# An attention block and a gated MLP: last bias, weight sums and one-column products in other places

## The diff under test

- The one-column products with `norm2_b` go from the second step of the second half to steps 2, 3 and 5 of the first (four, four and eight products, each seen as two instructions), from two halves of `fc1_w` loaded for them (512 KB each). They add on top of what the bank holds (`start=False`).
- The low parts of both MLP weights are made by VectorE, behind `low_of_gated` in step -2; before, VectorE made `wf1_lo` and GpSimd `wf2_lo` early in that step.
- `fc2_b` is no longer added to the residual by GpSimd (8 operations of 128 x 1024) but to the loaded `y` in the last runs, by GpSimd in halves (16 operations of 128 x 512).
- `late_sums` and `check_late` of the steps after 0 go from behind `gate` to behind `y_out`, at the head of the step, and the last ones one step later. The loads of the first residuals are issued a little later in their step.

```diff
-LATE_SUMS = {0: 0, 2: 1, 4: 2, 5: 3}
-LATE_CHECKED = {1: 0, 3: 1, 5: 2, 6: 3}
+LATE_SUMS = {0: 0, 2: 1, 4: 2, 6: 3}
+LATE_CHECKED = {1: 0, 3: 1, 5: 2, 7: 3}
-LAST_CHECKS = (5, 6)
+LAST_CHECKS = (5, 7)
...
# SyncE
+            def load_w1_half(n):
+                sp.wait_ge(s["bits_max"], 2)
+                sp.wait_ge(s["offsets"], n + 1)
+                sp.dma_start(w1_half[:], t["w_fc1"][:, :, n * TOK:(n + 1) * TOK]).then_inc(s["wf_in"], 16)
...
+                if i == 1:
+                    load_w1_half(0)
...
+                if i == 3:
+                    load_w1_half(1)
...
-                if i == E_STEPS[2]:
-                    sp.wait_ge(s["w_lo"], 3)
-                    sp.wait_ge(s["offsets"], 2)
-                    for n in range(YS - 1):
-                        load_residual(n)
...
                 front("e", i, "after_den")
+                if i == E_STEPS[2]:
+                    sp.wait_ge(s["w_lo"], 3)
+                    for n in range(YS - 1):
+                        load_residual(n)
# GpSimd
-            def bias_residual(i):
-                pool.wait_ge(s["cst_in"], 64)
-                pool.wait_ge(s["res_in"][i % YS], 16 * (i // YS + 1))
-                pool.tensor_tensor(y[:, i % YS], y[:, i % YS], fc2_bias[:].unsqueeze(1).to_broadcast([P, SUB, C]),
+            def bias_y(j, half):
+                part = slice(2 * half, 2 * half + 2)
+                pool.tensor_tensor(yg[:, part, :], yg[:, part, :], fc2_bias[:].unsqueeze(1).to_broadcast([P, 2, C]),
                                    ALU.add).then_inc(s["x_biased"], 1)
...
-                if i == E_STEPS[1]:
-                    pool.wait_ge(s["w_set"], 5)
-                    pool.tensor_tensor(wf2_lo[:], wf2_raw[:], wf2_hi[:].bitcast(F32), ALU.subtract) \
-                        .then_inc(s["w_lo"], 1)
...
-            for j in range(TILES - 1):
+            pool.wait_ge(s["cst_in"], 64)
+            for j in range(TILES):
                 pool.wait_ge(s["y_in"], 16 * (j + 1))
                 for half in (1, 0):
+                    bias_y(j, half)
+                for half in (1, 0) if j + 1 < TILES else ():
+                    pool.wait_ge(s["x_biased"], 2 * j + 2 - half)
                     pool.wait_ge(s["scaled"], 2 * j + 2 - half)
# VectorE
             def low_of_mlp_weights():
-                e.wait_ge(s["w_set"], 4)
+                e.wait_ge(s["w_set"], 5)
+                e.tensor_tensor(wf2_lo[:], wf2_raw[:], wf2_hi[:].bitcast(F32), ALU.subtract).then_inc(s["w_lo"], 1)
...
             def add_x2(i):
-                e.wait_ge(s["x_biased"], i + 1)
+                e.wait_ge(s["res_in"][i % YS], 16 * (i // YS + 1))
...
                     y_out(i - 1)
+                if i in LATE_CHECKED:
+                    for n in range(2):
+                        check_late(LATE_CHECKED[i], n)
+                if i > 0 and i in LATE_SUMS:
+                    late_sums(LATE_SUMS[i])
                 if valid(i + 2):
                     x1_out(i + 2)
...
-                if i == E_STEPS[1]:
-                    low_of_mlp_weights()
...
                     gate(i + 3)
-                if i in LATE_CHECKED:
-                    for n in range(2):
-                        check_late(LATE_CHECKED[i], n)
-                if i in LATE_SUMS:
+                if i == 0:
                     late_sums(LATE_SUMS[i])
...
-                if i == E_STEPS[1]:
-                    mlp_offsets()
                 if valid(i + 3):
                     low_of_gated(i + 3)
+                if i == E_STEPS[1]:
+                    low_of_mlp_weights()
# TensorE
+            def offsets_of_mlp(*parts):
+                for m in parts:
+                    half, column = divmod(m, KH // 2)
+                    e.wait_ge(s["wf_in"], 32 + 16 * half)
+                    for k in range(KC):
+                        last = e.matmul(mlp_sums[:, m:m + 1], w1_half[:, k, column * P:(column + 1) * P], par("norm2_b", k),
+                                        start=False, stop=(k == KC - 1), skip_group_check=True)
+                    if column == KH // 2 - 1:
+                        last.then_inc(s["offsets"], 1)
```

More of the change, by code:

```diff
@@ L312, in program @@
         acc = place("acc", [P, PIECE], RA + 45312, I32)
+        w1_half = place("w1_half", [P, KC, TOK], RA + 45312)
         wq_hi, wq_lo = (place(n, [P, KC, Q_WIDTH], RD + 8192 * i, F32R) for i, n in enumerate(("wq_hi", "wq_lo")))
@@ L372, in program @@
         wgu = place("wgu", [P, KH // 2, PIECE], RA, F32R)
-        xg2_hi, xg2_lo = (place(n, [P, KC, TOK], RA + 16416 + 4096 * i, F32R) for i, n in enumerate(("xg2_hi", "xg2_lo")))
+        xg2_hi, xg2_lo = (place(n, [P, KC, TOK], RA + 16384 + 4096 * i, F32R) for i, n in enumerate(("xg2_hi", "xg2_lo")))
         xg2 = xg2_lo[:].bitcast(F32)
@@ L407, in program @@
         kvp = kv_bank[:, 0:KC * (P + 1)].rearrange("p (k n) -> p k n", k=KC)
+        mlp_sums = kv_bank[:, 384:384 + KH]
         rotated = kv_bank[:, 0:KC * P].rearrange("p (k n) -> p k n", k=KC)
@@ L1024, in _ @@
                 front("e", i, "after_den")
-                if i == E_STEPS[1]:
-                    pool.wait_ge(s["w_set"], 5)
-                    pool.tensor_tensor(wf2_lo[:], wf2_raw[:], wf2_hi[:].bitcast(F32), ALU.subtract) \
-                        .then_inc(s["w_lo"], 1)
-                if i + 1 == 0:
-                    bias_residual(0)
                 front("e", i, "after_z")
-                if i >= 0 and valid(i + 2):
-                    pool.wait_ge(s["h_tok"], i + 2)
-                    bias_residual(i + 2)
                 if valid(i + 1):
@@ L1039, in _ @@
                 front("e", i, "after_num2")
-                if i == -1:
-                    bias_residual(1)
                 front("e", i, "after_back")
@@ L1296, in high_of_fc1 @@
             def high_of_fc1():
-                e.wait_ge(s["wf_in"], 48)
+                e.wait_ge(s["wf_in"], 80)
                 e.wait_ge(s["d_qprod"], TILES)
@@ L1666, in mask_kv, with mlp_offsets @@
                 last.then_inc(s["e_masked"], 1)
+            def mlp_offsets():
+                e.wait_ge(s["offsets"], 3)
+                e.wait_ge(s["e_kv"], NT)
+                at_ = PARAMS["fc1_b"][0]
+                e.tensor_tensor(fb[:], mlp_sums, prm[:, at_:at_ + KH], ALU.add).then_inc(s["biased"], 1)
             def copy_rotated(b, n):
@@ L1746, in _ @@
                     front("p", i, "after_a1")
+                if i == 5:
+                    mlp_offsets()
                 if ends_batch(i - 2):
@@ L1792, in low_of_mlp_weights @@
                 last.then_inc(s["w_lo"], 1)
[L1794 to L1797, removed]
             def denominators(b):
@@ L1932, in _ @@
                     low_of_gelu(i, KH - 2)
-                if valid(i + 3):
+                if valid(i + 3) and i != E_STEPS[1]:
                     lepe_side(i + 3, True)
                 front("e", i, "after_z")
+                if i == E_STEPS[1]:
+                    lepe_side(i + 3, True)
                 if valid(i):
@@ L2159, in _ @@
                         low_of_last_result(h)
-            e.wait_ge(s["y_in"], 16 * TILES)
+            e.wait_ge(s["x_biased"], 2 * TILES)
             for half in (1, 0):
@@ L2332, in starts @@
                     front(wide, "p", i, "first")
+                    if i == 5:
+                        offsets_of_mlp(4, 5, 6, 7)
                     if valid(i + 1) and i >= 0:
@@ L2340, in starts @@
                         a_channels(i + 3)
+                    if i == 3:
+                        offsets_of_mlp(2, 3)
                     if valid(i - 1):
@@ L2367, in rests @@
                         rotate_kv((i - 2) // NT, 0)
+                    if i == 2:
+                        offsets_of_mlp(0, 1)
                     if valid(i + 2):
@@ L2380, in first_half @@
                     rests((i,), wide)
[L2383 to L2390, removed]
             def denominators(b):
@@ L2486, in second_half @@
                         spread_z(i + 3)
-                    if i == E_STEPS[1]:
-                        offsets_of_mlp()
                     front(wide, "e", i, "after_z")
@@ L2587, in first_runs @@
             def first_runs(wide):
-                e.wait_ge(s["wf_in"], 48 + 16 * (KH // 2))
+                e.wait_ge(s["wf_in"], 80 + 16 * (KH // 2))
                 for t_ in range(BLOCK_RUNS):
```

## What the kernel has to compute

```python
    x = L0_attn_x
    xn = _layernorm(x, axis=-1)
    x = x + attn(xn, ...) + ffn(xn, ...)
# attn:
            x = x + _dwconv(x.transpose(0, 2, 1), cpe1_w, cpe1_b).transpose(0, 2, 1)
            shortcut = x
            xn = _ln(x, norm1_g, norm1_b)
            act_res = jax.nn.silu(xn @ actp_w + actp_b)
...
            x = shortcut + attn * act_res @ out_w + out_b
            x = x + _dwconv(x.transpose(0, 2, 1), cpe2_w, cpe2_b).transpose(0, 2, 1)
            xn2 = _ln(x, norm2_g, norm2_b)
            mlp = jax.nn.gelu(xn2 @ fc1_w + fc1_b, approximate=False) @ fc2_w + fc2_b
            return x + mlp
# ffn:
        h = jax.nn.silu(_tlin(x, w1_w, w1_s)) * _tlin(x, w2_w, w2_s)
        h = jax.nn.gelu(_tlin(h, h1_w, h1_s), approximate=False)
        h = jax.nn.gelu(_tlin(h, h2_w, h2_s), approximate=False)
        return _tlin(h, w3_w, w3_s)
```

## The kernel as it stood

| | |
|---|---|
| median of 3 runs | 1055.46 us (1053.26 to 1056.99) |
| profiled execution | 1053.32 us, span 1051.5 us |
| busy: PE, DVE, ACT, POOL | 1007.9, 761.2, 602.3, 238.8 us |
| DMA | 180.15 MB |

### Profiler output for the unedited kernel

The page is one execution under the profiler, slowest core; times in us unless marked ns, Lnnn a source line. Parts: engine busy times, 40 slices in busy tenths (PEclk is TensorE's granted clock), DMA queues, the critical chain, the costliest instruction groups (busy, mean ns, idle before and its releaser), DMA issues. The chain is left out here.

```text
span 1051.5 us, 17178 instructions
## 1 busy us (share of the span) xinstructions
PE 1007.9 (96%) x6628; PEld 900.5 (86%) x6628; DVE 761.2 (72%) x964; ACT 602.3 (57%) x875; POOL 238.8 (23%) x214
## 2 busy tenths in 40 slices
PE   3999999999999999999999999999999999999998
PEld 3778787888877778788888989989899999999998
DVE  6874689534548579988888566966878968777665
ACT  4788667676444364555655535556655654665444
POOL 3454255224305121111110130331300211101100
PEclk9999999999999999999999999999999999999999
DMA  8989614956784635523312573233494423222310
GB/s 311 411 250 387 204 61 150 331 210 210 269 295 163 197 121 202 181 81 125 136 61 81 216 279 126 81 100 132 150 374 166 160 81 121 91 71 86 116 41 22
DMA packets 68258, 180.15 MB, mean 171 GB/s; under 512 B 5024, under 2 KB 26144, under 8 KB 64544
## 3 DMA queue, kind: packets, MB, share of 16 engines
q1 hardware_dynamic: 68176, 179.03, 48.7%
HBM read 121.34 MB, written 66.06 MB: 178 GB/s over the span
## 5 line engine op out<-in xcount | busy, mean ns | idle before, releaser
L2278 PE MATMUL pr<-xp_hi,wb 128*128 128x256 f32 x1344 | 315.4, 280 | 1.5 <-DVE u L2012 1.4
L2278 PE MATMUL pr<-xp_lo,wb 128*128 128x256 f32 x1344 | 314.8, 279 | 0.0
L2278 PEld LDWEIGHTS pr<-xp_hi,wb 128*128 128x128 f32 x1344 | 252.0, 187 | 3.5 <-issue 3.4
L2278 PEld LDWEIGHTS pr<-xp_lo,wb 128*128 128x128 f32 x1344 | 253.8, 189 | 0.0
L2278 PE MATMUL pr<-u_hi,ring 128*128 128x512 f32 x256 | 102.3, 400 | 3.0 <-issue 1.2
L2278 PE MATMUL pr<-u_lo,ring 128*128 128x512 f32 x256 | 100.1, 391 | 0.0
L1426 ACT CAST xp_hi<-tf 128x1024 fp32r<-128x1024 f32 x48 | 50.2, 1046 | 56.1 <-PE pr L2278 19.9
L1056 POOL TENSOR_TENSOR ot<-ot,yg 128x512 f32<-128x512 f32 x14 | 25.2, 1804 | 241.8 <-DVE ot L2057 241.8
L2466 PE MATMUL pr<-wf_hi,h_hi 128*128 128x256 f32 x256 | 75.0, 293 | 0.7 <-DVE h_lo L1865 0.7
L2006 DVE TENSOR_TENSOR xp_lo<-tf,xp_hi 128x1024 fp32r<-128x1024 f32 x48 | 60.8, 1266 | 19.6 <-ACT xp_hi L1426 19.6
L2466 PE MATMUL pr<-wf_hi,h_lo 128*128 128x256 f32 x256 | 71.6, 280 | 0.0
(11 more groups left out here) (236 smaller groups left out, 2523.1 us busy)
## 6 DMA issues: line engine op xcount, KB each, us to landing
ring<-w_s SPq DMA_DIRECT2D x42, 512.0 KB, 7.4
uf<-h_s SPq DMA_DIRECT2D x16, 1024.0 KB, 5.0
wb<-s_s SPq DMA_DIRECT2D x8, 1024.0 KB, 9.6
wb<-w_s SPq DMA_DIRECT2D x6, 1024.0 KB, 10.9
vw<-v_s SPq DMA_DIRECT2D x8, 514.0 KB, 6.8
xt<-x SPq DMA_DIRECT2D x8, 512.0 KB, 6.1
xn_s<-xh SPq DMA_DIRECT2D x8, 512.0 KB, 8.9
stage<-w_gated SPq DMA_DIRECT2D x2, 2048.0 KB, 13.2
```

The lines of the kernel that those rows point to most:

```text
L2278: return e.matmul(bank, w.bitcast(dt), v_.bitcast(dt), start=first, stop=last, skip_group_check=True)
```

## Measured

New time over old: 0.9881, so faster.

The changed kernel takes 1043.89 us (median of 4 runs, 1043.39 to 1044.6) against 1056.22 us before (4 runs, 1053.26 to 1059.55): a ratio of 0.9881, 95% interval 0.9863 to 0.9898. It is 12.3 us faster, outside the range. The two profiled executions are closer, 1053.32 and 1043.39 us, spans 1051.5 and 1041.6 us.

The account below looks back on a forecast made before the run. The prediction took TensorE to bound the kernel, busy 1007.9 of 1051.5 us. Gains of 2.5 us at the second half's start and 2 us in steady steps, less 0.5 us, gave -4 us: 1051.5 us, within 1046.5 to 1056.5.

Parts of the forecast that it names:

- Moved into the attention's stage they cost the same there.: First half, attention's stage: the one-column products would hold TensorE 3.73 us, as at the start of the second half.
- The gain in step -2, put at 2.5 us: Start of the second half: no low clock and no wait behind the weights' low parts, together 2.5 us gained.
- 1.8 us for the low clock behind the products: Start of the second half: nine matmuls at granted clock 0.50 lost about 1.8 us; split products should avoid it.
- 1.17 us of wait behind the low parts: Start of the second half: the tile behind VectorE's weight remainders, made beside GpSimd's, kept TensorE waiting 1.17 us.
- the estimate of some 5 us: Behind the attention's gate, without GpSimd: VectorE's weight remainders would take some 5 us where it has room.
- the bias's 21.3 us on GpSimd: Steady steps of the second half: GpSimd's residual bias, 21.3 us, leaves this stage; part of the 2 us counted.
- The steady steps, put at 2 us: Second half's steady steps: VectorE's sums move ahead and GpSimd's residual bias leaves, together 2 us gained.
- their listed 3.3 us: Steady steps: listed waits for remainders behind VectorE's sums, 2.7 us at the output projection and 0.6 us at the MLP.
- The losses, put at 0.5 us: Last runs' 16 GpSimd bias additions, some 29 us, slowing VectorE, and 1 MB more loaded in attention's stage: 0.5 us lost.
- at the head of the step this work falls where VectorE would wait for the projection anyway: Steady steps: VectorE's sums, moved to the step's head, would fall into its wait for the projection.
- The prediction's strongest rival: Eight last runs: bias additions slow VectorE over 1 us each, TensorE waits, about 1059 us; slower had chance 0.08.

## Afterwards

### Why the prediction was wrong

The forecast was 4 us faster; the kernel became 12.3 us faster. The main cause has two equal parts, told apart on the chip. Moving the one-column products and the weights' low parts out of the second half's second step is worth 5.1 us: with both put back the changed kernel takes 1048.9 us, not 1043.9. Moving the last bias off the residual, together with the late sums and checks, is worth another 5.1 us: with both put back, 1049.0 us. Of this second part the bias has the whole. With the sums and checks in their old places, moving the bias alone takes the kernel from 1049.0 to 1042.4 us; moving the sums and checks alone gains 0.3 us (1048.7 us), and on top of the bias it costs 1.5 us, which is little more than the noise. Some 1 to 2 us are left over: the two parts and the changed kernel make 1054.1 us, and the kernel before had medians of 1055.2, 1055.7 and 1056.2 us on three occasions. All four parts together were not put back.

By stage, from the paired traces, the prediction was 3.2 us short in step -2 with the products' new places (a gain of 5.7 us, put at 2.5), 2.3 us in step -1 (put at nothing), 4.1 us in the steady steps (6.1, put at 2) and 1.3 us in the first runs (put at nothing), and it took off 5.2 us too little for the losses (5.7, put at 0.5). The two kinds of error cancel in part: with the losses counted rightly, the forecast would have missed by more.

**"Moved into the attention's stage they cost the same there."** So said the prediction of the one-column products, 3.73 us on TensorE before. This step failed. A TensorE that is busy 96% of the span still has waits, and the products went into them: the first sixteen instructions cost nothing (they stand in two waits of 0.86 and 0.85 us), and the other sixteen, 1.84 us long, replaced a wait of 0.63 us. In all 1.0 us was paid in the first half for what had taken 3.7 us. I set one price against the other without asking what TensorE did at the new places.

**The gain in step -2, put at 2.5 us.** The two terms, 1.8 us for the low clock behind the products and 1.17 us of wait behind the low parts, were right in kind and size: 1.6 and 1.6 us in the paired traces. (By themselves they make 3.0 us, of which 2.5 were counted.) The low parts took 2.29 and twice 1.28 us on VectorE at their new place, which is the estimate of some 5 us. The products' 3.6 us were missing, as told. I also took the clock for the products' affair and the wait for the low parts'. With the products alone put back the clock fell to 0.50 for 6.8 us; with the low parts alone put back it fell too, for 3.4 us, behind 4.89 us of idle TensorE. In the traces of the four kernels without either (the changed one, and it with the bias, the sums, or both put back) the clock was never low between 36 us and the tail. These are one execution of each kernel; others of the three undone ones had a mean granted clock of 0.997 or 0.998, so that they had a low stretch of their own is possible. Both had to go, and undoing either costs 5.9 or 6.3 us, no less than undoing both.

**The first residual was in no term.** Before, GpSimd's bias came between the residual's load and the addition that the second norm waits for: VectorE waited 3.01 us for it, then took 2.38 us for an operation on 128 x 4 elements beside the next bias, and TensorE waited 1.56 us behind that. These rows of the trace before show it:

```profile
369.01 1.23 DVE L1855 TENSOR_TENSOR y<-pr,y 128x1024 f32<-128x1024 f32 x1 [3.01 <-POOL y L1002]
...
370.22 2.42 POOL L1002 TENSOR_TENSOR y<-y,fc_bias 128x1024 f32<-128x1024 f32 x1
370.28 2.38 DVE L1561 SCALAR_TENSOR_TENSOR nb_h<-mv_h,rs_h 128x4 f32<-128x4 f32 x1
```

After the change the same small operation takes 0.15 us:

```profile
361.54 1.23 DVE L1861 TENSOR_TENSOR y<-pr,y 128x1024 f32<-128x1024 f32 x1 [1.46 <-DMA y<-x]
362.68 0.15 DVE L1563 SCALAR_TENSOR_TENSOR nb_h<-mv_h,rs_h 128x4 f32<-128x4 f32 x1
```

That was worth 2.3 us from before to after, and with the bias alone put back 3.9 us. The prediction counted the bias's 21.3 us on GpSimd, not the single place where it stood in a chain. The Trainium skill says in "SBUF — State Buffer", "Who interferes with whom", that a VectorE instruction with two inputs in SBUF contends with a GpSimd instruction that reads SBUF, under an exclusive lock, and that the order of issue decides who blocks. By that rule the small operation, which starts 0.06 us behind the bias, waits for the whole of it, and the trace agrees: it ends 0.02 us after GpSimd's.

**The steady steps, put at 2 us.** The prediction gave this gain to moving VectorE's sums ahead in the step and to the bias leaving GpSimd there. The waits for `pe_lo`, `pm_lo` and `h_lo` were worth 5.7 us (six of 0.88 to 1.02 us; the stretch as a whole gained 6.1). I had discounted their listed 3.3 us, and the list is itself too short: at 442.90 a matmul starts, at 443.80 the next, where the pair stands 0.12 us apart after the change. That is 0.78 us lost, and 0.11 more at the matmul behind it, of which the list shows 0.62. The timeline before:

```profile
442.90 0.28 PE L2466 MATMUL pr<-wf_lo,h_hi 128*128 128x256 f32 x1
443.80 0.50 PE L206 MATMUL pr<-pe_hi,wo_hi 128*128 128x512 f32 x1 [0.62 <-DVE pe_lo L1834]
```

And after:

```profile
437.76 0.28 PE L2482 MATMUL pr<-wf_lo,h_hi 128*128 128x256 f32 x1
437.88 0.39 PE L206 MATMUL pr<-pe_hi,wo_hi 128*128 128x512 f32 x1
```

A matmul's listed 0.28 us laps over its successor, which starts 0.12 us behind it, so the idle time begins late. The cause was wrong too, as the prediction put it (two gains that add), and also in my first theory afterwards. With the sums and checks back alone there is no wait for `pe_lo`, and the kernel takes 1042.4 us, no more than the changed one. With the bias back alone there is none either. With both back all four return. The traces show why: VectorE finishes `pe_lo` 2.5 us before it is needed in the changed kernel, the sums and checks take 1.2 us of that and the bias 2.0 us, and with both it is 0.7 us too late. Either move is enough.

**The losses, put at 0.5 us.** They were 5.7 us. 3.1 us are in step 1. The prediction had said that at the head of the step this work falls where VectorE would wait for the projection anyway; there it does not. The first check, two operations of 1.21 and 1.23 us, now stands ahead of `x1_out`, behind a reciprocal of 3.35 us, and holds up the remainders of the GELU; with the sums and checks back alone, 2.7 us of it went away. 2.6 us are at the beginning of the last runs. With the bias alone put back, 2.5 us of that went, but with the products put back, 1.2 us went too, and with the low parts put back 1.4 us, though the last runs are the same program there. With the bias and the sums both put back only 0.3 us went, since TensorE there waits 1.98 us for an operation of VectorE that a DMA (`h_s<-u`) had held up. So the bias's own share is not told apart from what depends on when the stage begins; this stays open. What the bias does is seen: beside it VectorE's `a_lo` took 2.19 us where others of its kind take 1.22 us. TensorE stood idle 0.97 us some 9 us on; that this comes of it is not shown (timeline of the changed kernel, 784 to 798 us):

```profile
784.73 3.15 POOL L1012 TENSOR_TENSOR yg<-yg,fc_bias 128x512 f32<-128x512 f32 x2 [44.55 <-DMA yg<-y_s]
786.77 2.19 DVE L2058 TENSOR_TENSOR a_lo<-c,a_hi 128x1024 fp32r<-128x1024 f32 x1 [0.19 <-ACT a_hi L1453]
...
792.96 1.22 DVE L2058 TENSOR_TENSOR a_lo<-u,a_hi 128x1024 fp32r<-128x1024 f32 x1 [1.73 <-ACT a_hi L1453]
...
797.68 0.36 PE L2286 MATMUL pr<-xp_hi,wb 128*128 128x256 f32 x1 [0.97 <-issue]
```

The prediction's strongest rival, over 1 us lost in each of the eight last runs beside the bias additions, did not come about: from 850 us on the two traces keep their distance of 9.6 us to the end.

**What is left over.** The traces differ by 9.9 us, the medians by 12.3. The profiled run of before is one of its fastest, and its mean granted clock, 0.998, is above the 0.996 that is the median of 17 further runs; the changed kernel has 1.000 in three of four runs. As an estimate from these rounded clocks, a mean lower by 0.001 costs about 1 us here, so some 1.5 to 2 us of the gap may be stretches at the low clock that the profiled run did not have. The 1.3 us of the first runs are in matmuls reading `xg2`, which start about 6 ns closer together than before: 227 ns in the changed kernel and in all six with parts undone, 233 ns before. The change also places that buffer 32 bytes lower, and so do the six; it was not tried by itself whether this is why. The moved pair of taps was not tried by itself either. With the products and low parts back it shows no gain, since step -2 is then as long as before to 0.1 us.

### What to carry to other kernels

Before pricing work that moves, read what its engine did at the new place: work put into a wait is free up to the wait's length, and an engine busy 96% of the time still has such waits. Undo parts of a change in pairs as well as alone. Two delays on the same chain cost nothing there while together they stay within its slack (here 1.2 and 2.0 us against 2.5): one undo was 1.5 us faster if anything, the other 4.8 us slower for another reason, and only the pair brought the shared waits back. For waits of a pipelined engine, take the distance between starts in both traces, not the idle time that is listed.

### What the runs showed of the hardware

- TensorE's granted clock fell to 0.50 (1.2 GHz) under a row of one-column products, in one case 0.6 us behind it, during which TensorE shows no idle time: 2.00 us busy of every 2.00 us, first 0.69 and then 0.50. The clock was low for 3.4 to 6.8 us there in all three profiled executions with the products in one row. Split in rows of 0.95, 0.95 and 1.84 us between full products, the same 32 instructions left it at 1.00 in all five profiled executions that have them so. The Trainium skill, "TensorE: Matmul & The Clock Gate", "What's actually happening", has the low state follow idleness; here a busy share of 1.00 went with it. After 4.89 us of idle time it fell as well, which agrees with that page. Behind a wait of 1.77 us it fell in one profiled execution and not in that of the changed kernel.
- One GpSimd operation of 4.61 us stretched a VectorE cast from 0.43 to 4.86 us, and one of 2.42 us an operation on 128 x 4 elements from 0.15 to 2.38 us.
- A matmul's listed time laps over the next: with 0.28 us listed they start 0.12 us apart, so a listed wait of 0.62 us was 0.78 us from start to start.
